# Causal attention: the diagonal of the exponentials, masked on GpSimd and summed on VectorE, or multiplied and summed by VectorE alone

## The chip, the cores and the metric

The kernel runs on one core of a Trainium2 chip. The metric is the time on the device in microseconds (us) of one execution. Before the change the median of three runs is 1316.49 us.

## The reference

Two blocks of attention and experts follow each other on x of 16 x 256 x 128. The change touches the attention of the second block alone, so only that is shown:

```python
def _L1_attn_ref(x, P_q, P_k, P_v, P_o):
    m = x.shape[1]
    Q = jnp.einsum('bmd,hdk->bhmk', x, P_q)
    K = jnp.einsum('bmd,hdk->bhmk', x, P_k)
    V = jnp.einsum('bmd,hdv->bhmv', x, P_v)
    logits = jnp.einsum('bhmk,bhnk->bhmn', Q, K) * math.sqrt(D_K)
    causal = jnp.tril(jnp.ones((m, m), dtype=bool))
    logits = jnp.where(causal[None, None], logits, -jnp.inf)
    key_weights = jax.nn.softmax(logits, axis=-1)
    o = jnp.einsum('bhmm,bhmv->bhmv', key_weights, V)
    y = jnp.einsum('bhmv,hdv->bmd', o, P_o)
    return y
...
x = x + _L1_attn_ref(xn, ...) + _L1_ffn_ref(xn, ...)
```

The sizes are b = 16 batches, m = 256 tokens, d = 128, h = 16 heads, dk = dv = 64. The einsum `bhmm,bhmv` takes only the diagonal of the softmax: each value row is scaled by the weight that its token gives to itself. So of the exponentials only two things are needed, the sum of each row and its diagonal element.

## The kernel before, in words

Every engine has its own instruction stream, written out in the order in which it runs, and the streams meet in semaphores. The second attention goes in 64 cycles, n = 0 to 63. A cycle is one group of four heads (g = n % 4) of one batch (b = n // 4). Tokens lie on the 128 partitions in two halves: the early half of the queries sees 128 keys, the late half 256. Per cycle the engines do this:

- TensorE makes the scores of the early half (`early`, L1704, and the causal mask added as a matmul, L1706), transposes earlier weighted values (`turn_o`, L1736), multiplies them with the output weights (`output1`, L1748), makes the scores of the late half (`late`, L1717 and L1720), the values (`values1`, L1729) and the queries and keys of cycle n + 2 (L1692).
- VectorE takes the maximum of each row of the early scores (`max0`, L1226) and of the late ones (`max1`, L1231), between them sums the masked diagonal of cycle n - 2 (`diagonal`, L1237), and then scales values by the shares (`weigh`, L1252). Once in four cycles it makes the shares, reciprocal (L1244) and product (L1246), and splits the next x into two parts (L1218, L1220); in two of four cycles it adds an output row block (L1262).
- ScalarE takes the exponentials with their row sums, four heads of the early half into EX0 (L719) and four of the late half into EX1 (L724), and copies results out of PSUM (L708, L731). Before the exponentials of cycle n it waits until the masks of cycle n - 2 are made, as EX0 and EX1 have two buffers.
- GpSimd multiplies the exponentials with the identity matrix, one operation of 128 x 512 per half (L511, L513), into DG. VectorE's one reduction of 128 x 1024 then gives the diagonals of both halves, `num`.

Other work is spread over these cycles by hand. During cycles 0 to 11 VectorE runs the ranking of the second block's experts, at most six small operations per cycle (`ranking`, L1053 to L1199). When it is done, GpSimd scatters token rows to expert slots, 64 indirect DMAs (L424), three behind each mask pair. The 16 experts run between cycles 35 and 36, and TensorE, ScalarE and VectorE leave the cycles for them. In cycles 36 to 63 GpSimd gathers the experts' results, 64 indirect DMAs (L433) into eight buffers, and VectorE adds them to X (`collect`, L1273), five in two cycles. The first block has the same collecting operation at L1008. SP's queue loads the first two experts' tokens as soon as all scatters have landed.

The names that matter: EX0, EX1 exponentials; DG the masked ones; num, den diagonal and row sum; share their quotient; ident the identity matrix; nm the negative maxima.

Of the kernel before, what the change touches and what calls it, by code (L numbers as in the profile page):

```python
# [20 lines left out]
ALU = mybir.AluOpType  # L21
ACT = mybir.ActivationFunctionType
AX = mybir.AxisListType
ds = bass.ds

P = 128
# [15 lines left out]
combined base_added  # L42
x1_ready x1_copied u_ready u_copied x_high pv_high pv_low s0_ready s1_ready max0_ready max1_ready exp0_done exp1_done diag_masked diag_summed
share_ready v1_ready o1_ready o1_turned o1_copied y_ready y_added out_sent
# [3 lines left out]
def build(nc, A, out):  # L48
# [27 lines left out]
    with ExitStack() as ctx:  # L76
# [317 lines left out]
        def _(pool):  # L394
# [110 lines left out]

            def diagonal(n, p):
                pool.wait_ge(s["exp0_done"], n + 1)
                if not (isinstance(n, int) and n < 2):
                    pool.wait_ge(s["diag_summed"], n - 1)
                eye = ident[:, :].unsqueeze(1).broadcast_to([P, 4, P])  # L510
                pool.tensor_tensor(DG[p][:, 0], EX0[p][:, :, :], eye, ALU.mult).then_inc(s["diag_masked"], 1)  # L511
                pool.wait_ge(s["exp1_done"], n + 1)
                pool.tensor_tensor(DG[p][:, 1], EX1[p][:, :, P:2 * P], eye, ALU.mult).then_inc(s["diag_masked"], 1)  # L513


            for n in range(4 * BEFORE):
                if n == 4 * RANKED:
                    pool.wait_ge(s["slots_ready"], 2)
                diagonal(n, n % 2)
                k = n - 4 * RANKED  # L520
                for m in range(max(3 * k, 0), min(max(3 * k + 3, 0), TOP * NT)):
                    scatter(1, XN, m)
            for p in range(2):
                pool.wait_ge(e_stored[p], 16 * (STEPS0 // 2 + E1 // 2))
            for n in range(4 * BEFORE, 4 * B):
                diagonal(n, n % 2)
                for m in range(fetched(n - CUT - 1), fetched(n - CUT)):
                    gather(1, m)


        @block.scalar
        def _(act):
# [177 lines left out]
            def exps1(n):  # L710
                g, gp, p = n % 4, n % 2, n // 4 % 2
                if n >= 2:
                    act.wait_ge(s["diag_masked"], 2 * n - 2)
                if g == 0 and n >= 8:
# [51 lines left out]
        def _(dve):  # L766
# [466 lines left out]

            def diagonal(n):
                g = n % 4
                dve.wait_ge(s["diag_masked"], 2 * n + 2)
                dve.tensor_reduce(num[n // 4 % 2][:, :, 4 * g:4 * g + 4], DG[n % 2][:, :, :, :], AX.X, ALU.add).then_inc(s["diag_summed"], 1)  # L1237

# [58 lines left out]
            def cycle(n, chain=iter(())):  # L1297

                b, g = n // 4, n % 4
                max0(n)  # L1300
                for _ in range(3):
                    next(chain, None)
                if n >= 2:
                    diagonal(n - 2)
                if g == 1 and b >= 1:
                    shares(b - 1)
                if g == 0 and b >= 2:
                    add_y(b - 2, 0)
                if g == 2 and b >= 2:
                    add_y(b - 2, 1)  # L1310
                max1(n)
                for _ in range(3):
                    next(chain, None)
                if n >= 5 and n != CUT:
                    weigh(n - 5)
                if g == 0 and b + 1 < B:
                    turn_l1(b + 1)
                for m in range(fetched(n - CUT - 3), fetched(n - CUT - 2)):
                    collect(m)
# [16 lines left out]
            weigh(LAST - 4, O1[:, :], 0)  # L1336
            diagonal(LAST - 1)
            add_y(B - 2, 0)
            diagonal(LAST)
            shares(B - 1)  # L1340
# [540 lines left out]
```

## Time and profile before

| | before |
|---|---|
| median of 3 runs | 1316.49 us |
| lowest and highest run | 1315.89 and 1324.0 us |
| profiled execution, its own time | 1316.63 us |
| its span, first to last instruction | 1314.9 us |
| PE, busy share of the span | 89% |
| DVE | 66% |
| ACT | 59% |
| POOL | 41% |
| mean granted TensorE clock | 0.913 |

PE is TensorE's matmuls, DVE is VectorE, ACT is ScalarE, POOL is GpSimd. A busy share is an average over stages with different limits; matmuls are pipelined, so a busy PE is not PE at its peak. Durations of successive rows of an engine overlap a little, so the time that an operation keeps its engine is better read as the distance between two starts than as its own duration.

### The profile page before, as it was taken

The page shows a single profiled execution, that of the slowest core. Times are in us where ns is not written, and L with a number is a line of the kernel's source. Part 1 is how long each engine was busy: PE and PEld are TensorE (multiplying, and loading weights), DVE is VectorE, ACT ScalarE, POOL GpSimd, SP SyncE. Part 2 cuts the span into 40 slices and gives each one's busy share as a digit, 9 for nine tenths or more (in the row PEclk, how much of TensorE's full clock was granted, in tenths as well). Part 3 has the DMA queues.
Part 4 walks back from the last instruction along what each step waited for, and adds up shares of the span by engine and source line. Part 5 has one row for each costly group of instructions (what it writes and reads, how often), then busy time and mean ns, then how long its engine had stood idle before and what let it go on. Part 6 is the DMA issues. An engine that isn't in the chain of part 4 may idle for free.

```text
span 1314.9 us, 26374 instructions
## 1 busy us (share of the span) xinstructions
PE 1171.5 (89%) x9525; PEld 851.7 (65%) x9525; DVE 865.5 (66%) x1355; ACT 776.6 (59%) x1856; POOL 542.5 (41%) x558
## 2 busy tenths in 40 slices
PE   3899999999899999999979357699999899999998
PEld 2555555557455555989864156478888677778886
DVE  6877777775786786222226456886777433599997
ACT  3777667666465676434445314478777522577885
POOL 6123231152115764000017721347888400388884
PEclk9699999988686999999995656899999999999999
DMA  6133331110012233677743300000001365111110
GB/s 171 58 115 114 129 145 61 50 50 26 26 50 83 91 107 122 187 202 201 201 128 86 85 12 1 1 1 23 33 32 34 90 167 168 45 27 45 44 46 27
DMA packets 129095, 107.95 MB, mean 82 GB/s; under 512 B 19248, under 2 KB 112992, under 8 KB 128992
## 3 DMA queue, kind: packets, MB, share of 16 engines
q1 hardware_dynamic: 116912, 79.02, 20.5%
q0 software_dynamic: 11072, 27.28, 6.4%
q8 instruction: 66, 1.08, 0.3%
q10 hardware_dynamic: 1008, 0.26, 0.1%
q14 instruction: 37, 0.30, 0.1%
HBM read 49.38 MB, written 31.46 MB: 61 GB/s over the span
## 4 chain that ended last, share of the span: by engine, by line
PE 50%; DVE 23%; issue 9%; SPq 7%; POOL 5%; DMA 3%; ACT 3%; DVEq 0%; POOLq 0%; ACTq 0%
PE ps L1436 8%; PE ps L1421 5%; PE ps L1401 4%; DVE negm L871 4%; PE ps L1692 3%; PE ps L1782 3%; POOL got L433 3%; PE ps L1380 3%; PE ps L1769 3%; DVE num L1237 3%; PE ps L1748 3%; DVE nm L1231 2%; PE ps L1717 2%; DVE X L1273 2%; SPq L302 2%
## 5 line engine op out<-in xcount | busy, mean ns | idle before, releaser
L871 DVE TENSOR_REDUCE negm<-ps 128x4 f32<-128x1024 f32 x256 | 311.2, 1222 | 107.8 <-PE ps L1401 105.1
L588 ACT ACTIVATE probs<-ps 128x1024 f32<-128x1024 f32 x256 | 261.0, 1025 | 144.5 <-PE ps L1421 143.5
L433 POOL DMA_INDIRECT got<-yg,slot_from x128 | 122.2, 955 | 204.0 <-DMA yg<-ey 169.4
L1436 PE MATMUL ps<-probs,va 128*32 128x256 f32 x2048 | 181.4, 429 | 4.7 <-ACT probs L588 1.0
L1421 PEld LDWEIGHTS ps<-rows 32*128 32x128 f32 x1024 | 84.5, 203 | 127.5 <-issue 101.8
L724 ACT ACTIVATE EX<-ps,nm 128x256 f32<-128x256 f32 x256 | 118.0, 474 | 65.7 <-DVE nm L1231 64.5
L511 POOL TENSOR_TENSOR DG<-EX,ident 128x512 f32<-128x512 f32 x64 | 82.2, 1284 | 173.3 <-ACT EX L719 155.7
L1421 PE MATMUL ps<-rows 32*128 32x256 f32 x1024 | 140.8, 356 | 7.0 <-DVE negm L871 5.9
L1401 PE MATMUL ps<-rows 31*128 31x256 f32 x1024 | 120.3, 315 | 13.0 <-DVE negm L871 6.7
L444 POOL CAST nat<-qk 128x512 fp32r<-128x512 f32 x32 | 19.5, 611 | 262.3 <-ACT qk L566 137.3
L599 ACT ACTIVATE eg<-ps,b1T 128x256 f32<-128x256 f32 x160 | 62.8, 475 | 88.0 <-PE ps L1584 88.0
L1401 PEld LDWEIGHTS ps<-rows 31*128 31x128 f32 x1024 | 87.6, 206 | 27.1 <-DVE negm L871 8.8
L719 ACT ACTIVATE EX<-ps,nm 128x128 f32<-128x128 f32 x256 | 91.3, 383 | 15.6 <-DVE nm L1226 15.4
L513 POOL TENSOR_TENSOR DG<-EX,ident 128x512 f32<-128x512 f32 x64 | 83.6, 1307 | 40.6 <-ACT EX L724 40.0
L1231 DVE TENSOR_REDUCE nm<-ps 128x4 f32<-128x1024 f32 x64 | 78.1, 1220 | 18.9 <-PE ps L1720 18.4
L1717 PE MATMUL ps<-U 64*128 64x256 f32 x512 | 75.3, 414 | 10.4 <-ACT EX L724 10.3
L1595 PE MATMUL ps<-ew,eg 128*128 128x128 f32 x640 | 80.1, 278 | 2.5 <-DMA ew<-in_L_ffn_w_dram 2.1
L1436 PEld LDWEIGHTS ps<-probs,va 128*32 128x32 f32 x2048 | 42.9, 113 | 56.4 <-issue 38.5
L1595 PEld LDWEIGHTS ps<-ew,eg 128*128 128x128 f32 x640 | 74.6, 192 | 6.8 <-issue 4.8
L1237 DVE TENSOR_REDUCE num<-DG 128x8 f32<-128x1024 f32 x64 | 77.3, 1208 | 0.3
L1584 PE MATMUL ps<-exT,ew 128*128 128x256 f32 x320 | 75.8, 380 | 1.5 <-DVE exT L973 1.5
L424 POOL DMA_INDIRECT xg<-YN,slot_to x64 | 62.4, 975 | 20.0 <-issue 18.2
(255 smaller groups left out, 2423.8 us busy)
## 6 DMA issues: line engine op xcount, KB each, us to landing
rows<-nat SPq DMA_DIRECT2D x96, 256.0 KB, 3.0
ew<-in_L_ffn_w_dram SPq DMA_DIRECT2D x80, 256.0 KB, 2.9
xg<-zeros POOLq DMA_DIRECT2D x20, 512.0 KB, 3.3
ex<-xg SPq DMA_DIRECT2D x40, 128.0 KB, 2.2
yg<-ey SPq DMA_DIRECT2D x40, 128.0 KB, 2.1
ex<-xg SPq DMA_DIRECT2D x16, 320.0 KB, 3.5
yg<-ey SPq DMA_DIRECT2D x16, 320.0 KB, 2.8
ew<-in_L_ffn_w_dram SPq DMA_DIRECT2D x32, 128.0 KB, 3.1
```

The costliest lines, as they stand in the source:

```text
L433: pool.indirect_dma_start(out=got[n % 8][:, :], out_offset=None, in_=yg[l], in_offset=bass.IndirectOffsetOnAxis(ap=slot_from[:, k, t:t + 1 ...
L588: act.activation(probs[:, u % 2, :, :], turned_at(n, u).rearrange("p b (g q) -> p (b g) q", g=2), ACT.Exp, scale=SCALE).then_inc(s["exp_do ...
L719: last = act.activation(EX0[gp][:, i, :], early_at(i), ACT.Exp, bias=nm[gp][:, 0, i:i + 1], accum_out=den[p][:, 0, 4 * g + i:4 * g + i + 1])
L724: last = act.activation(EX1[gp][:, i, :], late_at(i), ACT.Exp, bias=nm[gp][:, 1, i:i + 1], accum_out=den[p][:, 1, 4 * g + i:4 * g + i + 1])
L871: dve.tensor_reduce(negm[n % 2][:, sq, :].rearrange("p (d r) -> p d r", d=2)[:, :, at:at + 2], plain_at(n, u).rearrange("p b (g k) -> p b ...
L1231: dve.tensor_reduce(nm[n % 2][:, 1, :].rearrange("p (c r) -> p r c", r=2), ps[:, 4:6, :].rearrange("p r (c k) -> p r c k", c=2), AX.X, ALU ...
L1237: dve.tensor_reduce(num[n // 4 % 2][:, :, 4 * g:4 * g + 4], DG[n % 2][:, :, :, :], AX.X, ALU.add).then_inc(s["diag_summed"], 1)
L1401: last = pe.matmul(dst[:, di, dg * S:(dg + 1) * S], rows[j][r, 2 * c + dg, 0, sq * P:(sq + 1) * P], rows[j][r, 2 * c + dg, 1, :], start=Tr ...
L1421: last = pe.matmul(dst[:, di, dg * S:(dg + 1) * S], rows[j][r, 2 * c + dg, 1, kt * P:(kt + 1) * P], rows[j][r, 2 * c + dg, 0, :], start=Tr ...
L1436: last = pe.matmul(pv_at[32 * x:32 * x + 32, c * S:(c + 1) * S], va[j][:, kt].rearrange("p a b e -> p (a b e)")[:, at:at + 32], probs[:, u ...
L1595: last = pe.matmul(ps[:, 6 + p, k * D:(k + 1) * D], ex[p]["g"][:, f, k * P:(k + 1) * P], ex[p]["w2"][:, f, :], start=(f == 0), stop=(f == ...
L1717: pe.matmul(late_at(2 * c + r), u[h, c, P:2 * P], u[h, 2 + c, :], start=(c == 0), stop=False)
```

## The change

GpSimd makes no masks any more, and DG is only written as a by-product. VectorE runs, per head and half, one `tensor_tensor_reduce` of 128 x 128: exponentials times identity, summed over the row into one column of `num`. That is eight instructions per cycle in place of one. It does them for cycle n - 1 instead of n - 2. The first half's four wait for the early exponentials, the second half's four for the late ones, and both stand between the two maxima, the adding of y between them and the shares after them. ScalarE now waits for these sums instead of the masks. GpSimd's scatters follow each other as soon as the slots are ready, and its gathers as soon as the experts' results are stored. At the end, the last cycle's two halves follow each other in front of the last shares.

```diff
-            def diagonal(n, p):
-                pool.wait_ge(s["exp0_done"], n + 1)
-                if not (isinstance(n, int) and n < 2):
-                    pool.wait_ge(s["diag_summed"], n - 1)
-                eye = ident[:, :].unsqueeze(1).broadcast_to([P, 4, P])
-                pool.tensor_tensor(DG[p][:, 0], EX0[p][:, :, :], eye, ALU.mult).then_inc(s["diag_masked"], 1)
-                pool.wait_ge(s["exp1_done"], n + 1)
-                pool.tensor_tensor(DG[p][:, 1], EX1[p][:, :, P:2 * P], eye, ALU.mult).then_inc(s["diag_masked"], 1)
-            for n in range(4 * BEFORE):
-                if n == 4 * RANKED:
-                    pool.wait_ge(s["slots_ready"], 2)
-                diagonal(n, n % 2)
-                k = n - 4 * RANKED
-                for m in range(max(3 * k, 0), min(max(3 * k + 3, 0), TOP * NT)):
-                    scatter(1, XN, m)
+            pool.wait_ge(s["slots_ready"], 2)
+            for m in range(TOP * NT):
+                scatter(1, XN, m)
             for p in range(2):
                 pool.wait_ge(e_stored[p], 16 * (STEPS0 // 2 + E1 // 2))
-            for n in range(4 * BEFORE, 4 * B):
-                diagonal(n, n % 2)
-                for m in range(fetched(n - CUT - 1), fetched(n - CUT)):
-                    gather(1, m)
+            for m in range(TOP * NT):
+                gather(1, m)
...
             def exps1(n):
                 g, gp, p = n % 4, n % 2, n // 4 % 2
                 if n >= 2:
-                    act.wait_ge(s["diag_masked"], 2 * n - 2)
+                    act.wait_ge(s["diag_summed"], n - 1)
...
-            def diagonal(n):
-                g = n % 4
-                dve.wait_ge(s["diag_masked"], 2 * n + 2)
-                dve.tensor_reduce(num[n // 4 % 2][:, :, 4 * g:4 * g + 4], DG[n % 2][:, :, :, :], AX.X, ALU.add).then_inc(s["diag_summed"], 1)
+            def diagonal(n, half):
+                g, p, gp = n % 4, n // 4 % 2, n % 2
+                dve.wait_ge(s["exp1_done" if half else "exp0_done"], n + 1)
+                for i in range(4):
+                    src = EX1[gp][:, i, P:2 * P] if half else EX0[gp][:, i, :]
+                    last = dve.tensor_tensor_reduce(out=DG[gp][:, half, i, :], in0=src, in1=ident[:, :], scale=1.0, scalar=0.0, op0=ALU.mult, op1=ALU.add,
+                                                    accum_out=num[p][:, half, 4 * g + i:4 * g + i + 1])
+                if half:
+                    last.then_inc(s["diag_summed"], 1)
...
                 max0(n)
                 for _ in range(3):
                     next(chain, None)
-                if n >= 2:
-                    diagonal(n - 2)
-                if g == 1 and b >= 1:
-                    shares(b - 1)
+                if n >= 1:
+                    diagonal(n - 1, 0)
                 if g == 0 and b >= 2:
                     add_y(b - 2, 0)
                 if g == 2 and b >= 2:
                     add_y(b - 2, 1)
+                if n >= 1:
+                    diagonal(n - 1, 1)
+                if g == 1 and b >= 1:
+                    shares(b - 1)
                 max1(n)
...
-            diagonal(LAST - 1)
             add_y(B - 2, 0)
-            diagonal(LAST)
+            for half in range(2):
+                diagonal(LAST, half)
             shares(B - 1)
```

## Rows read from the trace of the kernel before

**Rows 1.** The page: the chain that ended last, by engine

```profile
PE 50%; DVE 23%; issue 9%; SPq 7%; POOL 5%; DMA 3%; ACT 3%; DVEq 0%; POOLq 0%; ACTq 0%
```

**Rows 2.** Windows: length, then busy us per engine, clock, DMA

```profile
803.00:873.00 70.00, 51.31 (x341) 38.03 (x341) 63.60 (x98) 39.73 (x155) 22.27 (x18) 0.87 0.00 1
873.00:1037.00 164.00, 156.49 (x1260) 130.41 (x1258) 119.25 (x150) 131.03 (x487) 131.42 (x119) 1.00 0.10 34
...
1150.00:1295.00 145.00, 141.46 (x1137) 116.92 (x1134) 140.98 (x193) 116.70 (x433) 119.22 (x108) 1.00 0.15 39
```

**Rows 3.** Timeline of VectorE, starts of cycles 12 and 16: start, duration

```profile
890.88 0.69 DVE L1226 TENSOR_REDUCE nm<-ps 128x4 f32<-128x512 f32 x1 [1.31 <-PE ps L1706]
...
914.26 0.69 DVE L1226 TENSOR_REDUCE nm<-ps 128x4 f32<-128x512 f32 x1 [1.32 <-PE ps L1706]
```

**Rows 4.** Timeline of VectorE and GpSimd, shares of cycles 21 and 25

```profile
945.96 2.08 DVE L1246 TENSOR_TENSOR share<-share,num 128x32 f32<-128x32 f32 x1
...
967.87 0.69 DVE L1226 TENSOR_REDUCE nm<-ps 128x4 f32<-128x512 f32 x1 [0.75 <-PE ps L1706]
...
970.17 2.90 DVE L1246 TENSOR_TENSOR share<-share,num 128x32 f32<-128x32 f32 x1
...
971.73 1.28 POOL L513 TENSOR_TENSOR DG<-EX,ident 128x512 f32<-128x512 f32 x1
...
974.25 0.68 DVE L1252 TENSOR_TENSOR O<-ps,share 128x512 f32<-128x512 f32 x1
...
981.10 0.69 DVE L1226 TENSOR_REDUCE nm<-ps 128x4 f32<-128x512 f32 x1 [1.31 <-PE ps L1706]
```

**Rows 5.** Timeline of VectorE, cycles 44 to 48

```profile
1181.52 0.68 DVE L1226 TENSOR_REDUCE nm<-ps 128x4 f32<-128x512 f32 x1
1182.12 1.20 DVE L1237 TENSOR_REDUCE num<-DG 128x8 f32<-128x1024 f32 x1
1183.25 0.27 DVE L1262 TENSOR_TENSOR X<-ps,X 128x128 f32<-128x128 f32 x1
1183.44 1.21 DVE L1231 TENSOR_REDUCE nm<-ps 128x4 f32<-128x1024 f32 x1
...
1188.78 1.20 DVE L1237 TENSOR_REDUCE num<-DG 128x8 f32<-128x1024 f32 x1
...
1190.47 0.19 DVE L1246 TENSOR_TENSOR share<-share,num 128x32 f32<-128x32 f32 x1
1190.70 1.23 DVE L1231 TENSOR_REDUCE nm<-ps 128x4 f32<-128x1024 f32 x1
...
1205.49 0.68 DVE L1226 TENSOR_REDUCE nm<-ps 128x4 f32<-128x512 f32 x1
```

**Rows 6.** Lines with their releasers: busy us, mean ns; one source: ns min/median/max

```profile
L1273 DVE SCALAR_TENSOR_TENSOR X<-got,tw,X 128x128 f32<-128x128 f32 x64 | 51.3, 824 | 2.5
...
L1008 DVE SCALAR_TENSOR_TENSOR X<-got,tw,X x64: 332/351/4500, 685.2 to 767.3; 128x128 f32<-128x128 f32 x64
```

**Rows 7.** One source (ns min/median/max, first and last start); timeline of ScalarE

```profile
L807 DVE TENSOR_SCALAR XN<-X,st x24: 336/342/344, 772.1 to 778.0; 128x128 f32<-128x128 f32 x24
...
1004.25 0.48 ACT L724 ACTIVATE EX<-ps,nm 128x256 f32<-128x256 f32 x1
...
1004.71 0.47 ACT L724 ACTIVATE EX<-ps,nm 128x256 f32<-128x256 f32 x1
...
572.76 1.57 ACT L599 ACTIVATE eg<-ps,b1T 128x256 f32<-128x256 f32 x4 [2.09 <-PE ps L1584]
```

**Rows 8.** Timeline of VectorE, first and last held-up operation of cycles 2 to 8

```profile
818.86 1.17 DVE L1063 TENSOR_TENSOR TA<-TA,rev 128x512 f32<-128x512 f32 x1
...
870.86 0.67 DVE L1195 TENSOR_TENSOR tw<-tw,tj 128x32 f32<-128x32 f32 x1
```

**Rows 9.** Timeline of VectorE, the last sum

```profile
1302.99 1.21 DVE L1237 TENSOR_REDUCE num<-DG 128x8 f32<-128x1024 f32 x1
```

**Rows 10.** One source of VectorE: ns min/median/max, starts, forms

```profile
L1075 DVE SCALAR_TENSOR_TENSOR LG<-OH,LG x2: 425/554/682, 338.0 to 816.1; 128x256 f32<-128x256 f32 x1, 128x512 f32<-128x512 f32 x1
```

More of the change, by code:

```diff
@@ L42 @@
 combined base_added
-x1_ready x1_copied u_ready u_copied x_high pv_high pv_low s0_ready s1_ready max0_ready max1_ready exp0_done exp1_done diag_masked diag_summed
+x1_ready x1_copied u_ready u_copied x_high pv_high pv_low s0_ready s1_ready max0_ready max1_ready exp0_done exp1_done diag_summed
 share_ready v1_ready o1_ready o1_turned o1_copied y_ready y_added out_sent
```

## The prediction, as it was made before the result

> **What bounds the kernel now.** I write X for the pitch of one new multiply-and-sum: the time from its start to the start of the next one. Nearly everything below hangs on X. The change touches only the second attention, whose 64 cycles run from 803 us to the end. The chain that ended last comes first: half of it is TensorE and a quarter VectorE [rows 1], so which of the two it is has to be read stage by stage. The table of windows gives that [rows 2]. The reader should compare TensorE's and VectorE's busy time with the length of each stretch. From 873 to 1037 us TensorE is busy 156.5 of 164.0 us and VectorE 119.3. From 1150 to 1295 us VectorE is busy 141.0 of 145.0 us. From 803 to 873 us VectorE has 63.6 of 70.0 us and TensorE 51.3.
>
> The start of each cycle is VectorE's row L1226 (the first maximum). In the middle stretch, which I call stage B (cycles 12 to 35), four cycles take 914.26 - 890.88 = 23.38 us [rows 3], with VectorE waiting for TensorE in front of its maxima. In the last stretch, stage C (cycles 39 to 63), four cycles take 1205.49 - 1181.52 = 23.97 us, and no row of VectorE shows a wait [rows 5]. Stage A (cycles 0 to 8) is VectorE's too, because the 60-odd small operations of the ranking are spread over it.
>
> **A stall that masks cause.** In cycle 25 the product L1246 of 128x32 elements takes 2.90 us, where the same one took 0.19 in cycle 45 [rows 4, 5]. It ends when GpSimd's mask product L513, the second of the two, ends (971.73 + 1.28 = 973.01) [rows 4]. The operations that grow in this way are those of VectorE with two inputs in SBUF. The collecting operation L1273 has a mean of 824 ns beside masks, while the same operation in the first block (L1008), where GpSimd issues only gathers, has a median of 351 ns [rows 6]. So the change has a gain as well as a cost: no masks, no such stalls.
>
> **The sum of a cycle of VectorE.** The old sum L1237 keeps the engine for 1183.25 - 1182.12 = 1.13 us [rows 5]. Ten collects fall to four cycles; at 0.81 each (the mean less a few hundredths of overlap [rows 6]) they are 8.1 us. Then 23.97 - 4 x 1.13 - 8.1 = 11.35 us are left for all else in four cycles: maxima, weighing, shares, splitting x, adding y. After the change four cycles of stage C need 11.35 + 10 x 0.36 (the undisturbed collect [rows 6], 0.01 for its waits) + 32X = 14.95 + 32X; four of stage B need 11.35 + 32X. TensorE's 23.38 us is the floor of both.
>
> **What X is.** No row has a multiply and sum in one instruction. Below: the cheapest 128x128 operation with two inputs, L1262, keeps VectorE for 1183.44 - 1183.25 = 0.19, say 0.20 us, but it reads PSUM and sums nothing [rows 5]. Nearer: 24 operations of 128x128, all in SBUF and two arithmetic steps each (L807), begin within 772.1 to 778.0 us, 5.9/23 = 0.26 apart, at 342 ns each, the duration of the undisturbed collect (351) [rows 6, 7]. To this comes the price of handing out the sum. VectorE has no such row; ScalarE has: with a sum its exponentials of 128x256 follow at 1004.71 - 1004.25 = 0.46 us [rows 7], without one four take 1.57 us, thus (1.57 - 0.475)/3 = 0.365 apart. That is 0.09 more. I take X = 0.26 + 0.09 = 0.35 us, since L807 is nearest in shape and place. The lower end is 0.20 with nothing for the sum; the upper end is 0.48, worked out under the second rival. Eight of them are 2.80 us where one sum took 1.13.
>
> **The change by stages.**
> - Stage A. Eight cycles (1 to 8) get a diagonal, 64X = 22.4 us; seven sums go, 7.9 us. Ten operations of ranking and shares stop being held up, from L1063 with 1.17 us (0.69 undisturbed) to L1195 with 0.67 (0.19) [rows 8]; their excess adds up to 4.5 us. Since VectorE has little idle time here [rows 2], the stage pays 22.4 - 7.9 - 4.5 = +10.0 us.
> - Stage B. Four of its six shares are held up. The first, 2.08 us at 945.96, lost 0.8 us; the next, in cycle 25, made cycles 25 and 26 last 981.10 - 967.87 = 13.23 us, where 11.6 is two undisturbed ones: 1.63 lost [rows 4]. Two more are like it. All four are 0.8 + 3 x 1.63 = 5.7 us, and they go. What is late next: in cycle 25 VectorE's second maximum ended 974.25 - 967.87 = 6.38 us after the cycle began, and 1.63 was lost, so 4.75 us is the time that TensorE allows [rows 4]. After the change, in the cycle of the shares, it ends after 0.60 + 2.80 + 0.79 + 1.13 = 5.32 us (first maximum, 1182.12 - 1181.52; eight new ones; the shares, 1190.70 - 1188.78 - 1.13; second maximum, taken as the old sum of the same size) [rows 5]; that is 0.57 too late, in six cycles: 3.4 us. The sum of VectorE's work is 11.35 + 11.2 = 22.6 us in four cycles, under the floor. Stage B: -5.7 + 3.4 = -2.3 us.
> - Stage C. 14.95 + 11.2 = 26.15 against 23.97 us, +2.2 for four cycles, and some six such groups: +13.1 us.
> - The end. The last sum L1237 at 1302.99 us stood between the last y and the last shares [rows 9], with the first half of it now equally late in the order: 8X - 1.13 = +1.7 us.
> - GpSimd. Its 128 masks (about 1.3 us each) go, 64 scatters are issued in one run after the ranking instead of three per cycle, the 64 gathers are held only by the eight buffers. SP's queue waits for the scatters before it loads the first experts, and gets there earlier; TensorE enters the experts only after cycle 35, so nothing is gained. ScalarE's wait for the masks becomes a wait for sums of one cycle before, which are done by then. All of this: nothing, hidden by TensorE's and VectorE's own order. The new wait of VectorE for the exponentials of the cycle before stands ahead of its second maximum, on which ScalarE waits; between that cycle's second maximum and this point lie weighing, collects, a maximum and four new operations, over 2.3 us, against ScalarE's four exponentials at 0.46 = 1.85. It costs nothing.
>
> Sum: 10.0 - 2.3 + 13.1 + 1.7 = +22.5 us. The profiled execution took 1316.63 us (span 1314.9, 1.7 around it), 0.1 from the median, 1316.49; so 1339 us.
>
> The Trainium skill (VectorE: DVE Perf Modes, section "Rules for kernel authors") tells one to keep the number of VectorE operations low; here one becomes eight. By that rule alone the sum would not be other than the one above, but it bears against this change, where the stalls of rows 4 speak for it.
>
> **Rivals.**
> 1. A cheap operation: X between 0.20 and 0.31. At 0.20 stage A is 12.8 - 12.4 = +0.4, B -5.7, C falls to the floor, 6 x (23.38 - 23.97) = -3.5, the end +0.5: 1308 us, faster by 0.6%. At 0.29 (0.20 + 0.09): +6.2 - 5.2 + 1.6 + 1.2 = +4, 1320 us. The balance turns at X = 0.28. For it: the row of 0.20; against it: the operands are all in SBUF. Likeliest inside it is no change.
> 2. An operation that takes two passes of time per element. L1075 takes 425 ns for 256 elements and 682 for 512, so 128 more are 0.13 us [rows 10], and X = 0.35 + 0.13 = 0.48: stage A 30.7 - 12.4 = +18.3; B 26.7 us for four cycles, 6 x 3.3 - 5.7 = +14.2; C 30.3, 6 x 6.3 = +38; the end +2.7: 1390 us. With the lower base, 0.42, it is 1363 us. Against it: L1075 has two inputs in SBUF and two steps itself, and those 0.13 us for 128 elements are one nanosecond each, a single pass. The Trainium skill (Vector Engine (DVE) Microarchitecture Reference, section "Points that are easy to get wrong") says that the layout with two sources halves its throughput when both are in SBUF and not bf16, for want of a port to read back the accumulator. By that rule this rival holds; rows 10 don't agree for the form without a sum.
> 3. The change does not free VectorE: two-input operations are held up by GpSimd's gathers and scatters as well. Collects would stay at 0.81, 6 x 4.5 = 27 us more, 1366 us. Against it: the median of L1008 [rows 6].
>
> **How the numbers follow.** The forecast's case (X from 0.32 to 0.41, 1330 to 1358 us) gets 0.43; rival 1 0.36, of which hardly any is below 1303; rival 2 0.13; rival 3 0.03; a gain over 1% that I have no mechanism for 0.05. One per cent, 13 us, is about what a measurement of this kernel tells from no change. Faster 0.05, same 0.36, slower 0.59. The range goes from 1308 (X = 0.20) to 1370, into the second rival.
>
> **What the profile after would show.** The pitch of the new rows gives X at once, and each term with it: cycles of 5.8 us in stage B but for the share cycles, four cycles of 26.2 us in stage C, L1273's successor near 0.35 us, no product over 0.2 us among the shares, the first eight cycles 10 us longer. The prediction is wrong if X is not within 0.32 to 0.41; or if X is right and stage A or C does not grow by 64 and 32 times it per group, which would mean that VectorE's sum was not the bound there.

## The result, and the profile after

The changed kernel takes 1314.87 us, the median of 20 runs (1301.28 to 1345.99), beside 1324.44 us for the kernel before in 20 runs on the same chip. The ratio is 0.9925, with a 95% interval of 0.9896 to 0.9954: faster by 0.75%, which is inside the 1% that I had called no change. Applied to the median that was known before, 1316.49 us, the ratio gives 1306.6 us. The forecast was 1339 us: the sign was wrong, and the time lies just under the range's lower end of 1308. The medians are of all 20 executions, and every ratio and interval here compares the fast ones alone, because some executions of either kernel have a lower granted clock and are over 1.5% longer than its fastest.

The rows below are of one profiled execution of the changed kernel: 1313.84 us, span 1311.9 us. The first block, whose code the change does not touch, took between 798.9 and 821.2 us in the profiled executions of this study. So stages are compared by the second attention alone, from its first maximum (L1210) to the end: 511.7 us before, 503.2 after, and 504.0 in another execution of the changed kernel. That is 8.5 us less. The two executions differ by 0.8 us, so smaller differences between single executions are not read as effects.

First, the page of the changed kernel: the chain that ended last, by engine.

```profile
PE 63%; DVE 14%; SPq 8%; issue 6%; POOL 4%; ACT 3%; DMA 3%; DVEq 0%; POOLq 0%; ACTq 0%
```

VectorE's share fell from 23% to 14%, TensorE's rose from 50% to 63% [rows 1]. The windows that answer to [rows 2] are next (from:to, length, busy us with the number of instructions of PE, PEld, DVE, ACT and POOL, granted clock, DMA share, GB/s).

```profile
809.00:879.00 70.00, 51.31 (x337) 38.13 (x334) 63.90 (x218) 38.69 (x152) 5.13 (x6) 0.83 0.01 5
879.00:1043.00 164.00, 159.73 (x1275) 133.31 (x1274) 125.53 (x557) 133.07 (x493) 57.16 (x59) 0.99 0.11 35
1157.00:1302.00 145.00, 143.46 (x1150) 120.34 (x1148) 129.40 (x569) 115.77 (x433) 50.91 (x53) 1.00 0.14 36
```

The third line is the one to read. VectorE had 140.98 of 145 us there and now has 129.40; TensorE went from 141.46 to 143.46. The stage has changed its bound. In the second line VectorE does more than before (125.53 against 119.25 us), and the stage is shorter all the same, because it had been TensorE's already and the stalls of its share cycles are gone. GpSimd fell from 131.42 to 57.16 and from 119.22 to 50.91 us.

Next, the timeline of VectorE in the changed kernel (start, duration, engine, line, operation; in square brackets idle time and what ended it). These are the starts of cycles 12 and 16, the share cycle 25 and the start of cycle 26 (973.61 to 979.40), the starts of cycles 44 and 48, and from cycle 63 the first of the eight multiplies and the second maximum behind them.

```profile
897.45 0.69 DVE L1210 TENSOR_REDUCE nm<-ps 128x4 f32<-128x512 f32 x1 [1.31 <-PE ps L1698]
...
920.83 0.69 DVE L1210 TENSOR_REDUCE nm<-ps 128x4 f32<-128x512 f32 x1 [1.32 <-PE ps L1698]
...
973.61 0.69 DVE L1210 TENSOR_REDUCE nm<-ps 128x4 f32<-128x512 f32 x1 [0.75 <-PE ps L1698]
974.21 0.28 DVE L1224 CUSTOM_DVE_ANT_0 DG<-EX,ident 128x128 f32<-128x128 f32 x1
974.42 0.08 DVE L1224 DVE_READ_ACCUMULATOR2_ANT num<- 128x1 f32 x1
974.42 0.28 DVE L1224 CUSTOM_DVE_ANT_0 DG<-EX,ident 128x128 f32<-128x128 f32 x1
974.63 0.08 DVE L1224 DVE_READ_ACCUMULATOR2_ANT num<- 128x1 f32 x1
...
976.29 0.19 DVE L1236 TENSOR_TENSOR share<-share,num 128x32 f32<-128x32 f32 x1
976.51 1.22 DVE L1215 TENSOR_REDUCE nm<-ps 128x4 f32<-128x1024 f32 x1
977.66 0.68 DVE L1242 TENSOR_TENSOR O<-ps,share 128x512 f32<-128x512 f32 x1
979.40 0.69 DVE L1210 TENSOR_REDUCE nm<-ps 128x4 f32<-128x512 f32 x1 [1.07 <-PE ps L1698]
...
1180.30 0.69 DVE L1210 TENSOR_REDUCE nm<-ps 128x4 f32<-128x512 f32 x1 [0.80 <-PE ps L1698]
...
1203.69 0.69 DVE L1210 TENSOR_REDUCE nm<-ps 128x4 f32<-128x512 f32 x1 [0.79 <-PE ps L1698]
...
1291.38 0.28 DVE L1224 CUSTOM_DVE_ANT_0 DG<-EX,ident 128x128 f32<-128x128 f32 x1
...
1293.08 1.22 DVE L1215 TENSOR_REDUCE nm<-ps 128x4 f32<-128x1024 f32 x1
```

Four readings:

- X is the distance between two multiplies: 974.42 - 974.21 = 0.21 us, and over the eight of cycle 63 (1293.08 - 1291.38)/8 = 0.213. I had taken 0.35. The readout of the sum is a row of its own, and it starts at 974.42 together with the next multiply, so it adds next to nothing to the distance.
- Four cycles of stage B take 920.83 - 897.45 = 23.38 us, as in [rows 3]. The share cycle takes 979.40 - 973.61 = 5.79 us where it and the next one took 13.23 [rows 4].
- The product of the shares (976.29) takes 0.19 us where it took 2.90 [rows 4].
- Four cycles of stage C take 1203.69 - 1180.30 = 23.39 us, against 23.97 [rows 5], and VectorE's first maximum now waits 0.8 us for TensorE, which [rows 5] did not show.

Last, three groups by source, over the whole second attention (shortest, median and longest in ns; first and last start in us).

```profile
L1224 DVE CUSTOM_DVE_ANT_0 DG<-EX,ident x512: 278/285/356, 820.5 to 1301.0; 128x128 f32<-128x128 f32 x171
L1224 DVE DVE_READ_ACCUMULATOR2_ANT num<- x512: 74/81/86, 820.7 to 1301.2; 128x1 f32 x171
L1263 DVE SCALAR_TENSOR_TENSOR X<-got,tw,X x64: 339/345/352, 1149.9 to 1294.8; 128x128 f32<-128x128 f32 x64
```

The 64 collects, 824 ns in the mean before [rows 6], all lie between 339 and 352.

The second attention by stages (us; a stage ends where the next one's first cycle starts; the experts are in 35 to 36). The columns to the right of "after" are of the experiments below.

| stage, by cycles | before | after | doubled | masks beside | ranking spread | one-input masks | last version |
|---|---|---|---|---|---|---|---|
| 0 to 9 (A) | 70.2 | 71.3 | 83.7 | 80.2 | 66.7 | 67.0 | 63.7 |
| 9 to 12 | 17.5 | 17.5 | 18.9 | 18.8 | 17.6 | 17.4 | 18.0 |
| 12 to 35 (B) | 140.2 | 134.5 | 145.6 | 145.8 | 135.3 | 134.5 | 134.5 |
| 35 to 36 | 100.2 | 100.6 | 103.4 | 102.5 | 100.5 | 101.0 | 101.0 |
| 36 to 39 | 18.9 | 18.5 | 20.2 | 19.4 | 18.5 | 18.5 | 18.5 |
| 39 to 63 (C) | 144.5 | 139.6 | 167.9 | 164.4 | 139.6 | 139.6 | 139.6 |
| 63 to the end | 20.1 | 21.2 | 27.4 | 23.5 | 21.2 | 20.4 | 20.4 |
| sum | 511.7 | 503.2 | 567.1 | 554.5 | 499.5 | 498.6 | 495.8 |

### The profile page after: what moved, and what is told of

The parts are those of the page before. It is cut to its first block, busy times and chain, and to the rows that moved or that the text cites. A ratio compares the mean times of both kernels' runs of the same rounds, so it can differ in the third digit from the quotient of the medians.

```text
span 1323.9 us, 27144 instructions
## 1 busy us (share of the span) xinstructions
PE 1186.0 (90%) x9525; PEld 862.3 (65%) x9525; DVE 859.6 (65%) x2315; ACT 775.2 (59%) x1856; POOL 378.9 (29%) x430
## 3 DMA queue, kind: packets, MB, share of 16 engines
q1 hardware_dynamic: 116912, 79.02, 20.1%
## 4 chain that ended last, share of the span: by engine, by line
PE 66%; DVE 12%; SPq 7%; issue 6%; POOL 4%; ACT 3%; DMA 3%; DVEq 0%; POOLq 0%; ACTq 0%
PE ps L1428 9%; PE ps L1413 6%; PE ps L1684 6%; PE ps L1393 5%; PE ps L1709 5%; PE ps L1740 4%; DVE negm L855 4%; PE ps L1721 3%; PE ps L1372 3%; PE ps L1774 3%; POOL got L433 3%; PE ps L1696 3%; PE ps L1761 3%; SPq L302 2%; PE ps L1728 2%
## 5 line engine op out<-in xcount | busy, mean ns | idle before, releaser
L1428 PE MATMUL ps<-probs,va 128*32 128x256 f32 x2048 | 186.5, 440 | 5.2 <-ACT probs L572 1.2
L1413 PE MATMUL ps<-rows 32*128 32x256 f32 x1024 | 143.9, 363 | 7.0 <-DVE negm L855 5.9
L1393 PE MATMUL ps<-rows 31*128 31x256 f32 x1024 | 123.9, 324 | 13.0 <-DVE negm L855 6.7
L1224 DVE CUSTOM_DVE_ANT_0 DG<-EX,ident 128x128 f32<-128x128 f32 x512 | 115.4, 285 | 0.3
L1393 PEld LDWEIGHTS ps<-rows 31*128 31x128 f32 x1024 | 92.2, 217 | 26.4 <-DVE negm L855 8.8
L424 POOL DMA_INDIRECT xg<-XN,slot_to x64 | 62.4, 975 | 117.8 <-DVE tmp L1158 98.6
L1709 PE MATMUL ps<-U 64*128 64x256 f32 x512 | 76.4, 419 | 13.1 <-ACT EX L708 13.1
L1587 PE MATMUL ps<-ew,eg 128*128 128x128 f32 x640 | 80.2, 278 | 2.4 <-DMA ew<-in_L_ffn_w_dram 1.8
L1210 DVE TENSOR_REDUCE nm<-ps 128x4 f32<-128x512 f32 x64 | 44.2, 690 | 45.1 <-PE ps L1698 43.1
L692 ACT ACTIVATE U<-ps 128x1024 f32<-128x1024 f32 x64 | 65.4, 1021 | 5.7 <-PE ps L1684 5.7
```

Of the source, the lines that this page charges most:

```text
L1224: last = dve.tensor_tensor_reduce(out=DG[gp][:, half, i, :], in0=src, in1=ident[:, :], scale=1.0, scalar=0.0, op0=ALU.mult, op1=ALU.add, a ...
L1393: last = pe.matmul(dst[:, di, dg * S:(dg + 1) * S], rows[j][r, 2 * c + dg, 0, sq * P:(sq + 1) * P], rows[j][r, 2 * c + dg, 1, :], start=Tr ...
L1413: last = pe.matmul(dst[:, di, dg * S:(dg + 1) * S], rows[j][r, 2 * c + dg, 1, kt * P:(kt + 1) * P], rows[j][r, 2 * c + dg, 0, :], start=Tr ...
L1428: last = pe.matmul(pv_at[32 * x:32 * x + 32, c * S:(c + 1) * S], va[j][:, kt].rearrange("p a b e -> p (a b e)")[:, at:at + 32], probs[:, u ...
L1587: last = pe.matmul(ps[:, 6 + p, k * D:(k + 1) * D], ex[p]["g"][:, f, k * P:(k + 1) * P], ex[p]["w2"][:, f, :], start=(f == 0), stop=(f == ...
L1709: pe.matmul(late_at(2 * c + r), u[h, c, P:2 * P], u[h, 2 + c, :], start=(c == 0), stop=False)
```

## The experiments

**e0_after.** The changed kernel, unedited, as the base of the others.

> The changed kernel itself, for its rows beside those of the kernel before on one chip. Theory (the port and the pitch): the pitch of a multiply-and-sum is 0.21 us, so stage B loses its four share stalls (-5.7 us), stage C falls from 24.0 us for four cycles to TensorE's 23.4 (-3.5 to -5 us), stage A and the end cost 1 to 2 us together: -7 to -10 us in the second attention, ratio 0.992 to 0.995. Rival (TensorE's clock): the measured gain is that of the first 800 us, whose clock differs from execution to execution; then the second attention takes as long as before and the ratio is 1.00 on one chip.

Measured: ratio 0.9846, interval 0.9784 to 0.9909, over five runs. The interval overlaps with that of the 20 runs of the result, and its profile is the one read above.

**e1_double: every multiply-and-sum twice.** If stages A and C follow VectorE's sum, they have to grow by the formulas of the prediction with X doubled; if VectorE had idle time that my sums overlooked, they would grow less.

```diff
 for i in range(4):
+    dve.tensor_tensor_reduce(out=DG2[gp][:, half, i, :], in0=src, in1=ident[:, :], ..., accum_out=num2[p][...])
     last = dve.tensor_tensor_reduce(out=DG[gp][:, half, i, :], in0=src, in1=ident[:, :], ...)
```

> The changed kernel with every multiply-and-sum made twice, the first into tiles that nobody reads, so that a head's half costs 0.43 us of VectorE in place of 0.21. It tests the prediction's sums by stage at a value of X inside the range that I forecast. Theory (VectorE's order decides as the sums say): against the kernel before stage A 128 x 0.213 - 12.4 = +14.9 us, stage B 6 x 1.6 - 5.7 = +3.9, stage C 6 x 4.6 = +27.5, the end +2.3: +48 us, ratio 1.033 to 1.040, four cycles of stage C at 28.6 us. Rival (VectorE has more slack than the sums say): under +25 us, ratio below 1.02.

Measured: ratio 1.0382 (1.0328 to 1.0437). The starts of two first maxima in stage C, four cycles apart, on VectorE's timeline:

```profile
1227.44 0.68 DVE L1212 TENSOR_REDUCE nm<-ps 128x4 f32<-128x512 f32 x1
...
1255.44 0.68 DVE L1212 TENSOR_REDUCE nm<-ps 128x4 f32<-128x512 f32 x1
```

28.00 us, with no wait in front of them; 14.95 + 32 x 0.427 = 28.6 was the formula's, 0.6 too much. Against before, the formulas at 0.427 give +14.9, +3.9, +27.5 and +2.3 us for A, B, C and the end; the table shows +13.4 (83.66 - 70.24), +5.4, +23.4 and +7.3. So the sums by stage hold to a few us (C is the worst, with 4.1 too much), and my prediction failed by the value put into them. The end grew by 5 us more than the formula: I had counted one diagonal there, and there are two (below), which is 2.3. In the rest, 2.7 us, TensorE's granted clock was lower: 0.69 from 1368 to 1373 us, 0.91 to 1379 and 0.87 behind that, against 1.00 in the last 20 us of the changed kernel's execution. How much of the 2.7 it makes was not measured.

**e2_parts and e8_immediate: the parts of the new operation.** Both leave the sums out (num holds ones, so the output is not the attention's), and do half of the products as a plain product of two inputs. The other half is an operation with two arithmetic steps and a scalar: in e2_parts the scalar is read per partition, in e8_immediate it is a constant in the instruction.

```diff
-    last = dve.tensor_tensor_reduce(out=DG[gp][:, half, i, :], in0=src, in1=ident[:, :], ...)
+    if half:   # e8_immediate: scalar=1.0
+        last = dve.scalar_tensor_tensor(out=DG[gp][:, half, i, :], in0=src, scalar=ones[:, 0:1], in1=ident[:, :], op0=ALU.mult, op1=ALU.mult)
+    else:
+        last = dve.tensor_tensor(DG[gp][:, half, i, :], src, ident[:, :], ALU.mult)
```

> The changed kernel without the sums of the diagonal: the four operations of the early half are plain products (tensor_tensor), the four of the late half are scalar_tensor_tensor with a scalar read per partition; num is filled with ones, so the weights are those of a diagonal of one. It measures the two terms of X. Theory: the plain product follows at 0.21 us, the same as with the sum, so handing out the sum costs nothing (the prediction had 0.09); the one with a scalar per partition follows at 0.26 to 0.27 us, as L807 did, so the scalar was what made L807 dearer. Rival: the plain product follows at 0.12 us or so and the sum costs the rest; or the one with the scalar also follows at 0.21, and L807 was dearer for another reason.

> As the run without sums, but scalar_tensor_tensor of the late half takes its scalar as a constant in the instruction. The sums of the diagonal are left out, num is ones. Theory (reading a scalar per partition is what made the pitch 0.26 instead of 0.20 us): the late half's four follow at 0.20 us, 283 ns each. Rival (the kind of operation makes it): they stay at 0.26 us and 343 ns.

Measured, e2_parts, VectorE's timeline with four like instructions drawn together (x4):

```profile
1003.58 0.89 DVE L1228 TENSOR_TENSOR DG<-EX,ident 128x128 f32<-128x128 f32 x4
...
1004.39 1.13 DVE L1225 SCALAR_TENSOR_TENSOR DG<-EX,ones,ident 128x128 f32<-128x128 f32 x4
```

The same view of e8_immediate:

```profile
1006.45 0.89 DVE L1225 SCALAR_TENSOR_TENSOR DG<-EX,ident 128x128 f32<-128x128 f32 x4
```

With one plain product at 283 ns, four in 0.89 us are (0.89 - 0.283)/3 = 0.202 us apart. With the scalar per partition one takes 343 ns and four are (1.13 - 0.343)/3 = 0.262 apart; with the constant 0.202 again. So the second arithmetic step costs nothing, the scalar read per partition 0.06 us, and the sum, as X = 0.213 shows, 0.01. L807 [rows 7] takes a mean and a factor per row from a tile and has the same 0.26 us and the same row of 342 ns, so its 0.26 was in all likelihood the price of its scalars, and not that of its shape; L807 itself was not varied. The single times, 1320.34 and 1316.62 us, tell nothing more.

**e3_beside: the masks kept on GpSimd beside the new operations.** GpSimd does its old products into a tile that nobody sums, and ScalarE still waits for them. This keeps the stalls and takes the new work as well. The scatters and gathers stand at their old places in this kernel, which e6_order prices alone.

```diff
+ pool.tensor_tensor(DG2[p][:, 0], EX0[p][:, :, :], eye, ALU.mult).then_inc(s["diag_masked"], 1)
...
  act.wait_ge(s["diag_summed"], n - 1)
+ act.wait_ge(s["diag_masked"], 2 * n - 2)
```

> The changed kernel, and GpSimd makes its masks as before beside it, into a tile that nobody reads, with the scatters and gathers in their old places; ScalarE waits for the masks as well. VectorE has the work of the changed kernel. Theory (two-input operations of VectorE wait while GpSimd's mask product runs): the multiply-and-sums, collects, shares and ranking steps are held up; some of the eight rows of a cycle last up to 1.3 us, four cycles of stage C take 27 to 30 us, and the time is 15 to 50 us above the kernel before, ratio 1.011 to 1.04. Rival (masks don't hold up VectorE; the gain came from the order of GpSimd's queue or the shorter wait of ScalarE): the time is that of the changed kernel with the old GpSimd order, ratio 0.99 to 1.00.

Measured: ratio 1.0326 (1.0274 to 1.0379); VectorE's timeline in stage C:

```profile
1202.16 0.28 DVE L1241 CUSTOM_DVE_ANT_0 DG<-EX,ident 128x128 f32<-128x128 f32 x1
1202.37 1.35 DVE L1241 CUSTOM_DVE_ANT_0 DG<-EX,ident 128x128 f32<-128x128 f32 x1
...
1212.95 3.42 DVE L1280 SCALAR_TENSOR_TENSOR X<-got,tw,X 128x128 f32<-128x128 f32 x2
1216.29 0.68 DVE L1227 TENSOR_REDUCE nm<-ps 128x4 f32<-128x512 f32 x1
...
1243.62 0.68 DVE L1227 TENSOR_REDUCE nm<-ps 128x4 f32<-128x512 f32 x1
```

and GpSimd's in the same stretch:

```profile
1202.29 1.28 POOL L514 TENSOR_TENSOR DG<-EX,ident 128x512 f32<-128x512 f32 x1 [1.29 <-ACT EX L725]
...
1213.40 1.28 POOL L512 TENSOR_TENSOR DG<-EX,ident 128x512 f32<-128x512 f32 x1
1214.63 1.26 POOL L514 TENSOR_TENSOR DG<-EX,ident 128x512 f32<-128x512 f32 x1
```

A multiply of 0.28 us takes 1.35 when a mask runs from 1202.29 to 1203.57, and two collects take 3.42 across two masks in a row. Four cycles last 1243.62 - 1216.29 = 27.33 us. The second attention is 554.5 us, 51.3 more than without the masks: here the stalls strike eight more operations in each cycle. So the change gains by taking the masks off GpSimd; putting the work on VectorE with them still there would have cost 3%. The Trainium skill (SBUF — State Buffer, section "Who interferes with whom") says that a VectorE instruction with two inputs in SBUF contends with a GpSimd instruction that reads SBUF. This trace agrees, with 1.35 against 0.28 us.

**e4_spread and e6_order: what the edit does by its order alone.** e4_spread is the changed kernel with the ranking's small operations spread over more cycles, so that stage A is less crowded. e6_order is the changed kernel with GpSimd's scatters and gathers back at the cycles where they stood before, three scatters per cycle.

```diff
 e4_spread, both places, and RANKED = 3 -> 6:
-    for _ in range(3):
+    for _ in range(3 if n < 3 else 1):
 e6_order, GpSimd:
-    for m in range(TOP * NT):
-        scatter(1, XN, m)
+    for n in range(4 * BEFORE):
+        pool.wait_ge(s["exp1_done"], n + 1)
+        ...
+        for m in range(max(3 * k, 0), min(max(3 * k + 3, 0), TOP * NT)):
+            scatter(1, XN, m)
```

> The changed kernel with the ranking spread thinner: six steps per cycle only in cycles 0 to 2, two per cycle from then on (the scatters start some nine cycles later, and end before the experts). Theory (after the change only stage A is still VectorE's, while stages B and C have 5 us of VectorE's time to spare in four cycles): cycles 3 to 8 shrink from 43 us towards TensorE's 35, the cycles to 22 pay at most half a microsecond per four: 5 to 8 us under the changed kernel, ratio to the kernel before near 0.985. Rival (the ranking's end lies on the path of the scatters and experts): the experts start later and the gain is given back there, the start of cycle 36 is where it was.

> The changed kernel with GpSimd's old order: three scatters per cycle behind the late exponentials from cycle 12, and the gathers behind those of their cycles, without masks. Theory (GpSimd's order costs and gives nothing): the time of the changed kernel, within 1.5 us of it in the second attention. Rival (earlier scatters and gathers are part of the gain): the experts start 1 us or more later and stage C is longer than 139.6 us for cycles 39 to 63.

Measured: e4_spread 0.9932 (0.9897 to 0.9968), e6_order 0.9883 (0.9838 to 0.9929). These ratios carry the first block's scatter; the second attention tells more. With the ranking spread it is 499.5 us, 3.7 less than 503.2: stage A gives 4.5, stage B takes 0.8 back. With the old order it is 503.8, 0.6 more: the order of GpSimd's transfers is worth nothing, as the prediction had said.

**e5_oneinput: the other way to lose the stalls.** The kernel before, whose masks are made on GpSimd by an operation with one input (it selects by position instead of multiplying by the identity). VectorE keeps its single sum per cycle.

```diff
-pool.tensor_tensor(DG[p][:, 0], EX0[p][:, :, :], eye, ALU.mult)
+pool.affine_select(out=DG[p][:, 0], in_=EX0[p][:, :, :], compare_op=ALU.is_equal, fill=0.0, base=0, pattern=[[0, 4], [-1, P]], channel_multiplier=1)
```

> The kernel before with its masks on GpSimd made by an operation with one input (affine_select keeps the diagonal and fills zeros elsewhere) in place of the product with the identity; VectorE keeps its one sum per cycle. Theory 1 (VectorE's second input is held up only while GpSimd reads two inputs): shares at 0.19 us, collects at 0.35, stage B -5.7 us, stage A -4.5, stage C at TensorE's floor: 12 to 16 us under the kernel before. Theory 2 (any reading of GpSimd holds it up for as long as it lasts): a mask takes 0.6 us (128x512 in bf16 took 634 ns at the start) in place of 1.28, so about half of the stalls stays: 6 to 9 us under the kernel before. Rival (the gain of the change comes from the sums' place one cycle earlier and the shorter wait of ScalarE): no gain here.

Measured: ratio 0.9876 (0.9817 to 0.9934). Sources over the second attention (shortest/median/longest in ns):

```profile
L511 POOL TENSOR_SCALAR_AFFINE_SELECT DG<-EX x64: 626/647/792, 802.5 to 1280.8; 128x512 f32<-128x512 f32 x64
L1275 DVE SCALAR_TENSOR_TENSOR X<-got,tw,X x64: 337/347/839, 1137.3 to 1282.3; 128x128 f32<-128x128 f32 x64
L1248 DVE TENSOR_TENSOR share<-share,num x16: 192/193/317, 845.0 to 1288.7; 128x32 f32<-128x32 f32 x16
```

The mask takes 0.65 us instead of 1.28, the collects have a median of 347 ns, and the longest share is 317 ns where it was 2.90 us. Some collects are still lengthened, up to 839 ns. VectorE's timeline shows which; the first row has three collects, the second two:

```profile
1184.12 1.09 DVE L1275 SCALAR_TENSOR_TENSOR X<-got,tw,X 128x128 f32<-128x128 f32 x3
...
1189.91 1.09 DVE L1275 SCALAR_TENSOR_TENSOR X<-got,tw,X 128x128 f32<-128x128 f32 x2
```

and GpSimd's masks in the same stretch:

```profile
1183.36 0.65 POOL L511 TENSOR_SCALAR_AFFINE_SELECT DG<-EX 128x512 f32<-128x512 f32 x1
...
1189.93 0.66 POOL L511 TENSOR_SCALAR_AFFINE_SELECT DG<-EX 128x512 f32<-128x512 f32 x1
```

Two collects beside a mask take as long as three behind one. Of the 64 collects 15 overlap with a mask, and 12 of these take 0.72 to 0.84 us; the 49 others all take 0.354 or less. So the selection with one input holds up VectorE's collects too, while it runs. What it changes is that it lasts half as long and meets fewer of them: before, 43 of the 64 overlapped with a mask, with a mean of 1.05 us. The time is the one that I had expected from the first theory, and the rows bear out the second one's hold-up; it costs little here, because stages B and C wait for TensorE and leave VectorE time to spare. Whether the number of inputs of GpSimd's operation matters apart from its length is not shown.

The second attention is 498.6 us: 13.1 less than before, and 4.6 less than with the change. Stages B and C are the changed kernel's to 0.1 us, both TensorE's. Stage A is 4.3 us shorter: its cycles have seven sums of 1.13 us there and not eight times 1.70, which is 13.6 - 7.9 = 5.7 us by VectorE's work alone.

**e7_both and e9_early: the two gains together.** e7_both is e5_oneinput with the ranking spread thinner, so that it ends in cycle 15 instead of 9; GpSimd's scatters, which wait for it, stand from cycle 14 on in place of 12, three per cycle. e9_early is the same with seven scatters in two cycles.

```diff
 e7_both, on e5_oneinput (RANKED = 3 -> 5; scatters from n == 14 on, k = n - 14):
-    for _ in range(3):
+    for _ in range(3 if n < 3 else 2):   # behind the first maximum; 1 behind the second
 e9_early, on e7_both:
-    for m in range(max(3 * k, 0), min(max(3 * k + 3, 0), TOP * NT)):
+    for m in range(min(max(7 * k // 2, 0), TOP * NT), min(max(7 * (k + 1) // 2, 0), TOP * NT)):
```

> The kernel before with one-input masks on GpSimd and with the ranking spread thinner: three steps per cycle from cycle 3, the scatters from cycle 14. Theory: one-input masks gave 13 us in the second attention; cycles 3 to 8, 41 us there, fall to some 37 us, and cycles 9 to 14 pay back under 1 us: 15 to 17 us under the kernel before, ratio 0.987 to 0.989 (the second attention 495 to 497 us from its first maximum to the end). Rival (the scatters, now finishing close to cycle 35, hold up the experts): cycle 36 starts later and the gain of 3 us is lost.

> As the run with one-input masks and the thinner ranking, with seven scatters in two cycles in place of six, so that the last is issued in cycle 32 instead of 35. Theory (there the experts waited for the last scatters, 106.96 us from cycle 35 to 36 instead of 101): cycle 35 to 36 falls back to about 101 us and the second attention takes 495 to 497 us from its first maximum to the end, 15 to 17 us under the kernel before, ratio 0.985 to 0.989. Rival (GpSimd, with masks and 3.5 scatters in a cycle of 5.8 us, is now the bound there): cycles 14 to 32 grow above 5.85 us and take the gain back.

Measured: e7_both 0.9873 (0.9793 to 0.9954), second attention 501.7 us. Stage A is 63.7 us, 3.3 less than e5_oneinput's, but cycle 35 to 36 with the experts takes 107.0. The timelines of four engines in turn show why, in order of time: the start of cycle 35, GpSimd's last scatter, SP's first load of the experts' tokens, TensorE's first turn of them, the start of cycle 36.

```profile
1028.82 0.69 DVE L1228 TENSOR_REDUCE nm<-ps 128x4 f32<-128x512 f32 x1 [1.31 <-PE ps L1708]
...
1034.78 1.01 POOL L424 DMA_INDIRECT xg<-XN,slot_to  x1 [0.16 <-issue]
...
1037.09 0.37 SPq L356 DMA_DIRECT2D ex<-xg  x1
...
1040.35 0.45 PE L1762 MATMUL ps<-ident,ex 128*128 128x128 f32 x1 [7.87 <-DMA ex<-xg]
...
1135.78 0.69 DVE L1228 TENSOR_REDUCE nm<-ps 128x4 f32<-128x512 f32 x1 [0.35 <-PE ps L1708]
```

The last scatter is issued after cycle 35 has begun, the load comes behind it, and TensorE stands for 7.87 us. The same rows of e9_early:

```profile
1004.62 1.00 POOL L424 DMA_INDIRECT xg<-XN,slot_to  x1 [0.17 <-issue]
...
1006.92 0.37 SPq L356 DMA_DIRECT2D ex<-xg  x1
...
1015.04 0.69 DVE L1228 TENSOR_REDUCE nm<-ps 128x4 f32<-128x512 f32 x1 [1.31 <-PE ps L1708]
...
1021.11 1.04 PE L1762 MATMUL ps<-ident,ex 128*128 128x128 f32 x5 [2.40 <-ACT U L710]
...
1116.05 0.69 DVE L1228 TENSOR_REDUCE nm<-ps 128x4 f32<-128x512 f32 x1 [0.35 <-PE ps L1708]
```

Now the load is 8 us ahead of cycle 35, TensorE's first turn waits for ScalarE as it does otherwise, and 1116.05 - 1015.04 = 101.0 us. The second attention is 495.8 us, 15.9 less than before and 7.4 less than the change's. Ratio 0.9815 (0.9750 to 0.9881), 1297.19 us: of the kernels run here it has the lowest ratio and the lowest median, and it does not contain the change. It and the changed kernel were not timed in one set, so their order rests on the second attention of the profiled executions, together with the ratios.

## Why the prediction was wrong

**The step that failed is "What X is": X = 0.26 + 0.09 = 0.35 us.** Measured, X is 0.213. Both terms were off. The 0.26 was the distance of L807's rows, chosen as "nearest in shape and place"; e2_parts and e8_immediate show 0.06 for a scalar read per partition, which L807 has and the new operation has not. I took shape for the likeness that counts. The row that was near in its operands, L1262 at 0.19 to 0.20, was the lower end. Two rows on show had both inputs in SBUF and no scalar per partition, and I used neither for this: the product L1246, 0.19 us for 32 elements [rows 5], and L1075, 425 ns for 256 and 682 for 512 [rows 10], thus 1.00 ns per element. They give 0.19 + 0.096 = 0.29 and 0.425 - 0.128 = 0.30 us for a row of 128 elements (an estimate; measured 0.285), and less the 0.08 by which L1262's row is longer than its distance [rows 5], 0.21 to 0.22. The 0.09 for handing out the sum came from ScalarE; on VectorE the readout row of 81 ns runs beside the next multiply, and 0.01 is left.

**The terms by stage, with the true X.** The prediction's own formulas at X = 0.213 (64X = 13.6, 32X = 6.8), beside the table:

| term | forecast at 0.35 | formula at 0.213 | measured |
|---|---|---|---|
| A | +10.0 | +1.2 | +1.0 |
| B | -2.3 | -5.7 | -5.7 |
| C | +13.1 | -3.5 | -4.9 |
| the end | +1.7 | +0.6 | +1.1 |
| sum | +22.5 | -7.4 | -8.5 |

- Stage A: +1.2 against +1.0, in part by luck. In e5_oneinput, where hardly an operation of this stage is held up (the longest product is 0.69 us, as undisturbed), the stage is 70.2 - 67.0 = 3.2 us shorter than before, where the stalls were priced at 4.5; and the new sums cost 4.3 against it, where the formula has 5.7. Both terms were about 1.3 too large, and they cancelled.
- Stage B: the four stalls went, as priced. The late second maximum, +3.4 us, did not come: it ended 977.66 - 973.61 = 4.05 us after the cycle's start, within the 4.75 that I had read as allowed.
- Stage C: 14.95 + 6.8 = 21.8 us is under TensorE's 23.38, so the stage falls to the floor, at 23.39. The missing 1.4 has two halves: the stage's mean before was 144.53/6 = 24.09 for four cycles, not 23.97, and after it is 139.64/6 = 23.27, not 23.38.
- The end: "8X - 1.13" counts one diagonal. Another stands in cycle 63 ahead of the second maximum (cycle 61's before, cycle 62's after): 2 x (1.70 - 1.13) = 1.15, against 1.07 measured.
- The neutral steps held: the order of the scatters and gathers (e6_order, 0.6 us), and the waits of ScalarE and VectorE, for stages B and C sit on TensorE's time.

**The rivals.** Rival 1, the cheap operation, is what happened, and its working gives 1308 us at X = 0.20; it had a chance of 0.36, and the forecast's case 0.43. Its place in the range was right, its weight was not: I held against it that the operands are all in SBUF, and L1246 and L1075 have theirs there. Rival 2, two passes per element, is refuted: they would have made X 0.42 or more. The Trainium skill (Vector Engine (DVE) Microarchitecture Reference, section "Points that are easy to get wrong") says that the layout `S2S2D2_STT` halves its throughput with two sources in SBUF that are not bf16. No row here shows a halving: the multiply-and-sum repeats every 0.213 us, scalar_tensor_tensor with a constant every 0.202 and the plain product every 0.202, all float32 in SBUF. The trace names the multiply-and-sum CUSTOM_DVE_ANT_0 and does not tell its layout. Rival 3, stalls from gathers and scatters, is refuted by the collects: 23 of them overlap with a gather, and all 64 lie at 339 to 352 ns.

**The rule on the number of operations.** Eight short operations take 8 x 0.213 = 1.70 us where one long sum took 1.13. The Trainium skill (VectorE: DVE Perf Modes, section "Rules for kernel authors") says to keep their number low; the trace agrees as to VectorE's own time, and e5_oneinput, which keeps the single sum, is 4.3 us shorter in stage A, the one of the three large stages that VectorE still bounds. The change is faster all the same, by what it takes from GpSimd.

## What to carry to other kernels

Price a new operation by a row that has the same operands (two tensors, a scalar per partition or none, where each lies), and only then by one with the same shape: a row of another size can be scaled, as L1246 and L1075 could. When one engine's operations swell beside another's, look first for a shorter form on the other engine, before moving its work: here that gave 4.6 us more than the move. And when work is spread to relieve a crowded stage, follow what waits for its end: 5.9 us came back in the experts until the scatters were sped up.

## What the runs showed of the hardware

- A VectorE multiply-and-sum of 128x128 float32 elements has a row of 285 ns and repeats every 0.213 us; its readout row of 81 ns overlaps with the next multiply. The plain product repeats every 0.202 us, an operation with two steps and a constant scalar every 0.202, with a scalar read per partition every 0.262.
- A two-input product on GpSimd (1.28 us for 128x512) holds up VectorE's two-input operations in SBUF until it ends, even two in a row (3.42 us for two collects). A one-input selection of the same size takes 0.65 us and holds them up as well: 12 of the 15 collects that overlap with one take 0.72 to 0.84 us, and none of the 49 others over 0.354. Gathers issued by GpSimd don't: 64 collects at 339 to 352 ns.
- The first block's time, with the same code, went from 798.9 to 821.2 us between profiled executions, in which the granted clock of that stretch was between 0.84 and 0.88. A difference of 8 us is safer read from the part that the edit touches.
